# Masks in 64x64 tiles in self and latent attention, and transposes by batch element in cross-attention

### Which function is being tuned?

```python
# self-attention (twice): causal
scores = jnp.einsum('bhqd,bhkd->bhqk', q * scale, k)
mask = jnp.tril(jnp.ones((q.shape[-2], k.shape[-2]), dtype=bool))
scores = jnp.where(mask, scores, jnp.finfo(jnp.float32).min)
p = jax.nn.softmax(scores.astype(jnp.float32), axis=-1)
o = jnp.einsum('bhqk,bhkd->bhqd', p, v)
# cross-attention (twice): the same without a mask, keys and values from ctx
# latent attention (once): keys masked for each sequence
sim = jnp.einsum('bhid,bhjd->bhij', q, k)
sim = jnp.where(media_mask[:, None, None, :], sim, neg_inf)
attn = jax.nn.softmax(sim, axis=-1)
out = jnp.einsum('bhij,bhjd->bhid', attn, v)
```

### Which lines change?

The masks of self and latent attention are written with four matmuls in 64x64 tiles (two halves of rows by two halves of columns) in place of two in 128x128. For the latent masks the raw mask is laid out anew, 32 partitions for each sequence in each half, and a table `pick_b` picks the row. In cross-attention each 128x128 transpose becomes two, one for each sequence, of 64 rows by 128 columns, each sequence into its own bank; the counter `pt_pe` rises by two after all sixteen, and ScalarE's copies are then one for each sequence.

```diff
@@ setup
+                    for r in range(2):
+                        for b in range(2):
+                            at = S * r + S // 2 * b
+                            nc.vector.tensor_copy(pick_b[S * r:S * r + S, b],
+                                                  const[S * r:S * r + S, C_IDENT + at:C_IDENT + at + 1].broadcast_to([S, S]))
...
-                    for u in range(2):
-                        sp.dma_start(km_raw[S * u:S * u + S], km[u:u + 1].broadcast_to([S, PAIRS, S])) \
+                    for u in range(4):
+                        sp.dma_start(km_raw[S // 2 * u:S // 2 * u + S // 2],
+                                     km[u % 2:u % 2 + 1].broadcast_to([S // 2, PAIRS, S])) \
                             .then_inc(keymask_in.handle, 16)
...
@@ self-attention, scores
-                        for r in range(2):
-                            nc.tensor.matmul(ps_s[:, 512 * r:512 * r + 512], ident_b[:],
-                                             causal_b[:].unsqueeze(1).broadcast_to([P, 8, S]),
-                                             start=True, stop=False, skip_group_check=True)
+                        for b in range(2):
+                            for r in range(2):
+                                rows = slice(S * r, S * r + S)
+                                nc.tensor.matmul(ps_s[b * S:b * S + S, 512 * r:512 * r + 512], ident_b[rows, rows],
+                                                 causal_b[rows].unsqueeze(1).broadcast_to([S, 8, S]),
+                                                 start=True, stop=False, skip_group_check=True)
...
@@ cross-attention
-                pt = ob("pt", [P, J, P])
+                pt = ob("pt", [P, 2, J, S])
...
                     def probs_t(p):
-                        for r, bank in enumerate((ps_p, ps_d)):
-                            pe.wait_ge(exp_ok.handle, exp_ok.at(p, r + 1))
-                            if pt_ok.due(p):
-                                pe.wait_ge(pt_ok.handle, pt_ok.at(p - 1, r + 1))
-                            for j in range(4):
-                                ins = nc.tensor.transpose(bank[:, j * P:j * P + P],
-                                                          probs[:, p % 2, (4 * r + j) * P:(4 * r + j + 1) * P], ident)
-                            ins.then_inc(pt_pe.handle, 1)
+                        if pt_ok.due(p):
+                            pe.wait_ge(pt_ok.handle, pt_ok.at(p))
+                        for k in range(2):
+                            pe.wait_ge(exp_ok.handle, exp_ok.at(p, k + 1))
+                            for j in range(4 * k, 4 * k + 4):
+                                for b, bank in enumerate((ps_p, ps_d)):
+                                    rows = slice(S * b, S * b + S)
+                                    ins = nc.tensor.transpose(bank[:, j * S:j * S + S],
+                                                              probs[rows, p % 2, j * P:j * P + P], ident[rows, rows])
+                        ins.then_inc(pt_pe.handle, 2)
...
-                                                       pt[:, j, b * S:b * S + S],
+                                                       pt[:, b, j],
...
-                            nc.scalar.activation(pt[:, 4 * r:4 * r + 4].rearrange("p j q -> p (j q)"), bank,
+                            nc.scalar.activation(pt[:, r].rearrange("p j q -> p (j q)"), bank,
                                                  ACT.Copy).then_inc(pt_ok.handle, 1)
...
@@ latent attention, scores
-                        for h in range(2):
-                            nc.tensor.matmul(ps_s[:, 512 * h:512 * h + 512], ident_b[:],
-                                             keymask[:, p:p + 1, :].broadcast_to([P, 8, S]),
-                                             start=True, stop=False, skip_group_check=True)
+                        for b in range(2):
+                            for h in range(2):
+                                rows = slice(S * h, S * h + S)
+                                nc.tensor.matmul(ps_s[b * S:b * S + S, 512 * h:512 * h + 512], pick_b[rows, b],
+                                                 keymask[rows, p:p + 1, :].broadcast_to([S, 8, S]),
+                                                 start=True, stop=False, skip_group_check=True)
```

More of the change, by code:

```diff
@@ L135, in build @@
         block_b = sb("block_b", [P, P], BF16)
+        pick_b = sb("pick_b", [P, 2, S], BF16)
         keymask = sb("keymask", [P, PAIRS, S], BF16)
@@ L853, in _ @@
                         if p == 1:
-                            dve.wait_ge(keymask_in.handle, 32)
+                            dve.wait_ge(keymask_in.handle, 64)
                             nc.vector.tensor_scalar(keymask[:], km_raw[:], 1.0, -MASKED, ALU.subtract, ALU.mult)
```

### What did one profiled run look like?

The page is one execution under the profiler, slowest core; times in us unless marked ns, Lnnn a source line. Parts: engine busy times, 40 slices in busy tenths (PEclk is TensorE's granted clock), DMA queues, the critical chain, the costliest instruction groups (busy, mean ns, idle before and its releaser), DMA issues.

```text
span 2431.5 us, 62427 instructions
## 1 busy us (share of the span) xinstructions
PE 2269.9 (93%) x24066; PEld 1841.4 (76%) x24067; DVE 1401.2 (58%) x2837; ACT 1142.3 (47%) x2617; POOL 653.4 (27%) x833
## 2 busy tenths in 40 slices
PE   5969999979979997999999979998999989998998
PEld 3647888857659996788888859996888866667998
DVE  4756666647763333666666555545666655764333
ACT  3765445437653332444344335445455436664333
POOL 1552222226642221111111110002222215652222
PEclk9989999979989998999999989998999998999999
DMA  6620000020022113000000010000000002001111
GB/s 199 81 37 18 16 16 15 14 76 24 28 82 61 58 58 129 5 2 2 2 2 2 2 36 1 0 0 19 16 16 13 16 13 83 26 30 59 58 58 42
DMA packets 78750, 85.79 MB, mean 35 GB/s; under 512 B 19907, under 2 KB 69648, under 8 KB 78384
## 3 DMA queue, kind: packets, MB, share of 16 engines
q1 hardware_dynamic: 56016, 41.55, 7.3%
q10 hardware_dynamic: 14128, 19.74, 2.6%
q0 software_dynamic: 8368, 21.15, 2.4%
HBM read 52.35 MB, written 21.40 MB: 30 GB/s over the span
## 4 chain that ended last, share of the span: by engine, by line
PE 85%; DVE 4%; ACT 2%; issue 1%; ACTq 1%; POOL 0%; DMA 0%; POOLq 0%; DVEq 0%; SPq 0%
PE ps_all L2200 3%; PE ps_all L2202 3%; PE ps_all L2201 3%; PE ps_all L1431 3%; PE ps_all L1059 3%; PE ps_all L1457 3%; PE ps_all L1029 3%; PE ps_all L1832 3%; PE ps_all L1443 3%; PE ps_all L984 3%; PE ps_all L985 2%; PE ps_all L986 2%; PE ps_all L1043 2%; PE ps_all L2225 2%; PE ps_all L2227 2%; PE ps_all L2226 2%
## 5 line engine op out<-in xcount | busy, mean ns | idle before, releaser
L1224 POOL TENSOR_TENSOR s_kx<-s_qkt,const 128x512 f32<-128x512 f32 x128 | 131.6, 1049 | 448.0 <-ACT s_qkt L1154 448.0
L539 POOL TENSOR_TENSOR a_probs<-a_probs,a_sm 128x1024 f32<-128x1024 f32 x32 | 60.9, 1904 | 385.0 <-DVE a_sm L534 385.0
L1580 POOL TENSOR_TENSOR c_kx<-c_qkt,const 128x512 f32<-128x512 f32 x128 | 130.6, 1037 | 118.1 <-ACT c_qkt L1523 117.9
L2200 PE MATMUL ps_all<-f_wh,f_xh 128*128 x396 | 154.4, 390 | 5.3 <-DVE f_xl L2348 5.3
L1162 ACT ACTIVATE s_pt<-ps_all 128x512 f32<-128x512 f32 x128 | 69.6, 595 | 185.8 <-PE ps_all L1043 185.8
L2201 PE MATMUL ps_all<-f_wh,f_xl 128*128 x396 | 148.5, 375 | 0.0
L2202 PE MATMUL ps_all<-f_wl,f_xh 128*128 x396 | 148.5, 375 | 0.0
L1921 ACT ACTIVATE self_w<-ps_all,a_q_bias 128x256 f32<-128x256 f32 x128 | 53.8, 471 | 196.7 <-PE ps_all L1768 196.7
L2343 DVE SCALAR_TENSOR_TENSOR f_h<-ps_all,rstd,f_act_g 128x688 f32<-128x688 f32 x66 | 61.7, 935 | 142.0 <-PE ps_all L2202 128.9
L2225 PE MATMUL ps_all<-f_dh,f_hh 128*128 x396 | 116.9, 295 | 4.0 <-DVE f_hl L2358 4.0
L510 DVE TENSOR_REDUCE s_mx<-ps_all 128x8 f32<-128x512 f32 x128 | 82.5, 686 | 60.6 <-PE ps_all L1029 60.6
(11 more groups left out here) (319 smaller groups left out, 7423.6 us busy)
## 6 DMA issues: line engine op xcount, KB each, us to landing
s_v_swap<-s_v_own SPq DMA_DIRECT2D x128, 68.0 KB, 2.1
f_x_in<-x_sorted SPq DMA_DIRECT2D x66, 128.0 KB, 2.0
x_res<-x_sorted SPq DMA_DIRECT2D x66, 128.0 KB, 2.1
x_sorted<-x_res POOLq DMA_DIRECT2D x1, 4224.0 KB, 17.2
l_rows<-in_x SPq DMA_DIRECT2D x32, 128.0 KB
x_res<-in_x SPq DMA_DIRECT2D x32, 128.0 KB
x_res<-x_back SPq DMA_DIRECT2D x1, 3584.0 KB, 14.4
l_rows<-in_ctx SPq DMA_DIRECT2D x32, 64.0 KB
```

What stands on the lines that cost most here:

```text
L1224: ins = nc.gpsimd.tensor_tensor(kx[:, p % 2, c], qkt[:, p % 2, 2 + c].rearrange("p (b k) -> p b k", b=2).unsqueeze(2) .broadcast_to([P, 2, ...
L1580: ins = nc.gpsimd.tensor_tensor(kx[:, p % 2, b], qkt[:, p % 2, 1, b * S:b * S + S].unsqueeze(1).broadcast_to([P, RH, S]), const[:, C_H8X:C ...
L2200: nc.tensor.matmul(bank, x_high, wh[:, w_at], start=(c == 0), stop=False)
```

### What were the times without the change?

| | |
|---|---|
| median of 3 runs | 2440.89 us (2437.07 to 2441.07) |
| the profiled execution | 2433.26 us, span 2431.5 us |
| TensorE busy | 2269.9 us, 93% of the span |
| VectorE, ScalarE, GpSimd busy | 58%, 47%, 27% |
| TensorE in the chain that ended last | 85% |
| mask matmuls, self-attention (L1021) | 128, 379 ns each |
| mask matmuls, latent attention (L1804) | 64, 391 ns each |
| transposes, cross-attention (L1443) | 512, 280 ns each |

### What was expected?

Where the change acts, TensorE was taken to set the pace, with ScalarE level with it in cross-attention. Self-attention masks -15, latent masks -7 and cross-attention +13 sum to -9 us: 2432 us, range 2415 to 2452.

### What happened to the run time?

The kernel now needs 1.1% less time.

The changed kernel takes 2413.51 us, the median of 4 runs (2412.03 to 2418.93), against 2440.98 us before: the ratio is 0.9888, with a 95% interval of 0.9859 to 0.9917, some 27 us less.

What follows compares the result with a forecast made beforehand.

Steps and rivals of the forecast that it cites:

- term for cross-attention: Cross-attention: the first copy waits for all sixteen transposes, so the product starts 0.2 us later, 64 times: +13 us.
- Masks, predicted -22 us: Self and latent attention: four overlapping 64x64 matmuls take about 0.29 us, not 0.52; -15 us in 64 steps, -7 in 32.
- Transposes, TensorE's part: Cross-attention: sixteen half transposes take 0.65 us against 0.93, saving TensorE 0.25 us without shortening the step.
- ScalarE is thus level with TensorE there: Cross-attention: ScalarE's output copy ends at 611.81, just before the product at 612.01, so TensorE's saving will not shorten the step.
- The prediction's rival: Masks lose 0.1 us in 96 steps, transposes take 0.9 us or more, +0.45 us in 64: about 2479 us; slower 0.20.

### Why was the prediction wrong?

The main cause of the measured gain of some 27 us is the masks: with them alone the kernel took 2419.48 us, where the kernel before took 2442.26 in the same set of runs, and by the profiles their stages became shorter by 13.3 us (the two self-attentions) and 10.2 us (the latent one). The transposes add some 8 us: the two cross-attentions are 8.2 us shorter, and with the transposes changed alone the time was 2432.02 us. The forecast was -9 us. It missed by its term for cross-attention, +13 us where -8 was measured.

*Masks, predicted -22 us: right in the mechanism, near in size.* Four matmuls on the four quarters of the array were expected to overlap and to take about 0.29 us instead of 0.52. They take 0.24 us. But the 0.52 us held a change of tile size between masks and scores; this change now comes ahead of the masks and costs 0.09 us there, so that a step of self-attention gains 0.21 us where 0.23 was forecast. The prediction put the masks 0.05 us too long and left this move out, and the two errors nearly cancel. The latent steps gained some more than forecast; that stage itself differs by 1.5 us between two profiles in which it is not changed (437.4 and 435.9 us), and with the masks it spanned 427.2 us in one profile and 428.9 in another, so that its gain is known only as 7 to 10 us. The Trainium skill, "TensorE: Matmul & The Clock Gate", section "The mechanism", puts the span of matmuls packed side by side at the duration of one of them and about 4 ns for each further tile; the trace agrees, as the four last 0.40 us each by their records and 0.41 us together.

*Transposes, TensorE's part: half right.* Sixteen half transposes were expected to take 0.65 us instead of 0.93, and do. The size is in part luck: three quarters of 0.93 us, the reason given, would be 0.70. In the middle of the group a pair of halves, which does the work of one whole transpose, starts every 0.062 us, where whole ones came every 0.109 us, little more than half; the rest of the 0.65 us lies at the two ends of the group. The matmuls behind them pay 0.10 us of the saving back: from the first of the query projection to the first of the key projection there were 0.44 us and are now 0.54. The prediction left that out. The Trainium skill, "TensorEngine Tiling (Array Packing)", section "Key Properties", says that a change of the tiling mode drains TensorE; that agrees with this 0.10 us, and with the 0.09 us ahead of the masks, though no run here separates a drain from other costs of the change. TensorE's net saving is then 0.18 us a step; with ScalarE's copy of the output moved ahead of its copy of queries and keys, the step lost about that (5.25 to 5.06 us).

*"ScalarE is thus level with TensorE there": the step that failed.* The prediction held that ScalarE's row of copies sets the start of the product with the values, and that any delay of the first copy comes through whole: +0.2 us in 64 steps, +13 us. Two things were wrong in it.

First, ScalarE had 0.19 us of slack. The third copy of its row, of queries and keys, waited about 0.14 us for TensorE's projection, and the copy of the output ended 0.20 us ahead of the product, where 0.14 us is enough. This shows when the eight old transposes are reported late and nothing else is changed: the copy of the output then ended 0.14 us ahead of the product, the first copy came 0.44 us later and the product only 0.25. What set the product's start before was TensorE's own work: the product came 0.37 us behind TensorE's transposes of the inputs, and comes 0.37 us behind them again when the copy of the output is moved out of its way. The new transposes lie ahead of the projection and of those of the inputs, so the change brought both forward.

Secondly, the delay was mis-sized: the first copy starts 0.76 us after the first transpose and did start at 0.69, 0.07 us later and not 0.2. The prediction compared 0.65 and 0.45 us, the times until TensorE's next matmuls could begin. By the records the sixteen end 0.71 us after the first start and the first four of the old ones 0.66 us, and ScalarE starts 0.03 to 0.05 us behind either.

TensorE is thus ready for the product 0.18 us earlier, 2.37 us after the first transpose. ScalarE, which begins 0.07 us later but no longer waits for the projection, now holds it until 2.43 us; it was 2.55 before. That is 0.12 us a step, -8 us in place of +13.

Had the cross-attention been taken as -8 us, the forecast would have been -15 - 7 - 8 = -30 us, 2411 us, beside the measured 2413.51 us. The prediction's rival, that tiles sharing columns of the array take turns, does not fit the 0.24 us of the masks, and the sixteen transposes took 0.65 us, not the 0.9 us or more that it asked for.

### What carries over to other kernels?

An engine that works without visible idle time between two waits is not shown to be full: compare the distance of two starts with what the operations between them take elsewhere, and look for the producer of each input, since a wait in the middle of a row of copies can depend on the very engine that the change makes faster. Masks that 128x128 identity matmuls wrote were had here in 0.24 us instead of 0.52 from four 64x64 tiles; the matmuls behind them use such tiles anyway, so the change of tile size is only moved ahead of the masks. Splitting one group alone into tiles costs a switch at its end, here 0.10 us of the 0.28 saved.

### What did the runs show of the hardware?

Sixteen transposes of 64 rows by 128 columns, in turns on the two halves of rows and into two banks, hold TensorE for 0.65 us, the changes of tile size at both ends included; eight whole 128x128 ones took 0.93 us. In the middle of a group a pair of halves starts every 0.062 us, a whole one every 0.109 us. Four bf16 matmuls of 64x64 by 512 columns started within 0.01 us of each other and took 0.24 us together, little more than the 0.22 us from one 128x128 matmul of 512 columns to the next. So the four mask tiles, two of which share each half of the columns of the array, did not take turns. A change of tile size cost about 0.09 us ahead of the masks and 0.10 us behind the half transposes.
